# The first two batches of an attention opened inside the last frames of the feed-forward network before it

**Profile.** One profiled execution on the slowest core, in us unless ns is written; L12 is line 12 of the kernel. 1 busy time (PEld: TensorE's weight loads), 2 busy tenths in 40 slices (PEclk: granted clock), 3 DMA queues, 4 the chain that ended last, 5 costly groups with the idle time before them and its releaser, 6 DMA issues. The chain is left out here.

```text
span 2321.5 us, 34404 instructions
## 1 busy us (share of the span) xinstructions
PE 1886.8 (81%) x12909; PEld 866.4 (37%) x12909; DVE 1277.3 (55%) x2906; ACT 1048.8 (45%) x1768; POOL 744.9 (32%) x820
## 2 busy tenths in 40 slices
PE   1788888735465999898899999589999986899998
PEld 0233233224342555454444444323233323444443
DVE  0666566457743666665111011089899944677663
ACT  0266555612111555555322222148888873444432
POOL 2366666544532222220101000123322204544320
PEclk9799889968775999999899999769999997999999
DMA  8223342000004322340000000222342201000000
GB/s 193 55 56 65 72 84 56 1 0 1 0 11 97 68 56 57 84 83 2 1 0 0 0 1 0 51 61 56 72 93 57 56 10 38 1 5 10 5 5 14
DMA packets 70270, 91.58 MB, mean 39 GB/s; under 512 B 13228, under 2 KB 63773, under 8 KB 65229
## 3 DMA queue, kind: packets, MB, share of 16 engines
q1 hardware_dynamic: 64536, 84.42, 17.5%
q10 hardware_dynamic: 5568, 4.96, 0.7%
HBM read 49.10 MB, written 39.85 MB: 38 GB/s over the span
## 5 line engine op out<-in xcount | busy, mean ns | idle before, releaser
L578 DVE TENSOR_REDUCE mx<-ps 128x1 f32<-128x512 f32 (+3 forms) x1536 | 756.5, 549 | 340.4 <-PE ps L287 146.9
L487 ACT ACTIVATE Pr<-ps 128x1024 f32<-128x1024 f32 (+3 forms) x512 | 354.8, 704 | 264.8 <-PE ps L263 144.9
L281 PE MATMUL ps<-Kst,Qst 63*128 63x512 bf16 (+3 forms) x1024 | 267.7, 330 | 65.5 <-DMA Kst<-parts_scratch 40.0
L258 PE MATMUL ps<-Qst,Kst 64*128 64x512 bf16 (+3 forms) x1024 | 256.8, 325 | 52.0 <-issue 32.9
L480 ACT ACTIVATE Pr<-ps 128x512 f32<-128x512 f32 x512 | 274.7, 601 | 50.1 <-PE ps L316 44.7
L301 PE MATMUL ps<-Pr,V 128*32 128x512 f32 (+3 forms) x2048 | 209.5, 483 | 30.1 <-ACT ctxU L493 24.9
L328 PE MATMUL ps<-Kst,Qst 63*128 63x512 bf16 x512 | 168.0, 404 | 25.8 <-DMA Kst<-parts_scratch 20.0
L2548 POOL TENSOR_TENSOR ve<-mv,eps 128x4 f32<-128x4 f32 x41 | 8.2, 199 | 539.7 <-DVE mv L2537 539.5
L258 PEld LDWEIGHTS ps<-Qst,Kst 64*128 64x128 bf16 x1024 | 75.6, 95 | 261.9 <-ACT Pr L487 137.9
L342 PE MATMUL ps<-Pr,V 128*32 128x256 f32 x2048 | 165.1, 395 | 8.6 <-ACT ctxU L493 7.7
L1233 DVE SCALAR_TENSOR_TENSOR f_shared<-ps,w_L_s_w,f_own 128x512 f32<-128x512 f32 x32 | 23.4, 748 | 263.9 <-ACT f_own L1195 231.5
(11 more groups left out here) (302 smaller groups left out, 3387.5 us busy)
## 6 DMA issues: line engine op xcount, KB each, us to landing
Qst<-parts_scratch SPq DMA_DIRECT2D x48, 384.0 KB, 5.4
Kst<-parts_scratch SPq DMA_DIRECT2D x48, 384.0 KB, 8.3
parts_scratch<-qpart SPq DMA_DIRECT2D x48, 192.0 KB, 2.7
parts_scratch<-kpart SPq DMA_DIRECT2D x48, 192.0 KB, 2.7
parts_scratch<-qpart SPq DMA_DIRECT2D x48, 128.0 KB, 2.6
parts_scratch<-kpart SPq DMA_DIRECT2D x48, 128.0 KB, 2.7
parts_scratch<-qpart SPq DMA_DIRECT2D x48, 64.0 KB, 2.3
parts_scratch<-kpart SPq DMA_DIRECT2D x48, 64.0 KB, 2.3
```

Of the source, the lines that this page charges most:

```text
L258: mm = pe.matmul(out, k.Kst[rows, b.par, 2 * q + tile, P * jt:P * jt + P], k.Qst[rows, b.par, 2 * q + tile, T - W:T], start=True, stop=not ...
L281: mm = pe.matmul(ps[:, 4 + a, lo:lo + W], k.Qst[rows, n.par, pair, P * it:P * it + P], k.Kst[rows, n.par, pair, 0:W], start=True, stop=not ...
L487: act.activation(k.Pr[:, g % 2, 2 * tile:2 * tile + 2, 0:W], ps[:, 2 * tile:2 * tile + 2, 0:W], ACT.Exp).then_inc(self.s_exp.sem, 1)
L578: dve.tensor_reduce(k.mx[:, half, at:at + 1], ps[:, bank, lo:lo + W], AX_X, ALU.max, negate=True).then_inc(self.s_max.sem, 1)
```

**Old kernel.**

| what | value |
|---|---|
| time, median of 3 runs | 2322.84 us (2321.91 to 2326.98) |
| profiled execution | 2323.32 us, span 2321.5 us |
| TensorE (PE) busy | 1886.8 us, 81% |
| VectorE (DVE) busy | 1277.3 us, 55% |
| ScalarE (ACT) busy | 1048.8 us, 45% |
| GpSimd (POOL) busy | 744.9 us, 32% |
| 464.00 to 685.20 us (fp4 FFN) | PE 109.92, DVE 147.44, POOL 105.10 us busy |
| 1102.00 to 1483.00 us (ternary FFN) | PE 344.35, DVE 40.59 us busy |

**Computes.**

```python
x = x + _L0_attn_ref(_layernorm(x), ...)   # 16 heads of 8, block mask, biases
x = x + _L0_ffn_ref(_layernorm(x), ...)    # fp4(x) @ fp4(w), silu(gate) * up, fp4(h) @ fp4(w_down)
x = x + _L1_attn_ref(_layernorm(x), ...)   # W + 2 A B for q, k, v; ALiBi, causal
x = x + _L1_ffn_ref(_layernorm(x), ...)    # ternary 128 -> 512 -> 512 -> 512 -> 128
x = x + _L2_attn_ref(_layernorm(x), ...)   # full softmax, no output projection
...
```

**Patch.** Batch 0 of the alibi and of the full attention is projected and split inside the last two frames of the FFN before it: on TensorE between products of the FFN, the split on VectorE. Batch 1 is turned and projected to q and k in the FFN's last frame; its split runs on GpSimd in frame -1. SyncE no longer waits for the FFN's end before it moves parts and stacks of these attentions. In the first attention, frame -1 projects both batches, with batch 0 split on VectorE and its Q stack read before the k parts are written. In the fp4 FFN, gates are taken two frames ahead, into four gate tiles, and the order of VectorE and GpSimd within a frame changes. In the block and alibi attentions the order of the scores, the fills for the maxima and the context product within a slot changes. The LoRA fold moves into the fp4 FFN as well.

```diff
+def projecting(f, s, opened):
+    if f.c == -1 and opened:
+        return f.plus(NB + 2), 0
+    if f.c == -1 and 11 <= s <= 13:
+        return f.plus(2), s - 9
+    if f.c != 0 and 2 <= s <= 4:
+        return f.plus(1), s
+    return f.plus(NB + 1), 0
+
...
+    def open_turn(self, pe, n, bank):
+        pe.wait_ge(self.s_xn.sem, self.s_xn.at(n))
+        self.k.transpose4(pe, bank, self.k.xn[:, n.par, :]).then_inc(self.s_xnT_ps.sem, 1)
+
+    def open_queries(self, pe, n, bank):
+        pe.wait_ge(self.s_xnT.sem, self.s_xnT.at(n))
+        pe.matmul(bank, self.w["q"], self.k.xnT[:, :], start=True, stop=True).then_inc(self.s_q_ps.sem, 1)
+
+    def open_keys(self, pe, n, bank):
+        pe.wait_ge(self.s_q.sem, self.s_q.at(n))
+        pe.matmul(bank, self.w["k"], self.k.xnT[:, :], start=True, stop=True).then_inc(self.s_k_ps.sem, 1)
+
+    def open_values(self, pe, n, bank):
+        pe.wait_ge(self.s_k.sem, self.s_k.at(n))
+        for t in range(NT):
+            mm = pe.matmul(bank[:, P * t:P * t + P], self.k.xnT[:, P * t:P * t + P], self.w["v"],
+                           start=True, stop=True)
+        mm.then_inc(self.s_v_ps.sem, 1)
+
+    def open_turned(self, act, n, bank):
+        act.wait_ge(self.s_xnT_ps.sem, self.s_xnT_ps.at(n))
+        act.wait_ge(self.s_v_ps.sem, self.s_v_ps.at(n.plus(-1)))
+        act.activation(self.k.xnT[:, :], bank, ACT.Copy).then_inc(self.s_xnT.sem, 1)
+
+    def opened_queries(self, act, n, bank):
+        act.wait_ge(self.s_q_ps.sem, self.s_q_ps.at(n))
+        act.wait_ge(self.s_split.sem, self.s_split.at(n.plus(-1), 4))
+        act.activation(self.k.qf[:, :], bank, ACT.Copy, scale=1.0 / math.sqrt(DH)).then_inc(self.s_q.sem, 1)
+
+    def opened_keys(self, act, n, bank):
+        act.wait_ge(self.s_k_ps.sem, self.s_k_ps.at(n))
+        act.wait_ge(self.s_split.sem, self.s_split.at(n.plus(-1), 8))
+        act.activation(self.k.kf[:, :], bank, ACT.Copy).then_inc(self.s_k.sem, 1)
+
+    def opened_values(self, act, n, bank):
+        act.wait_ge(self.s_v_ps.sem, self.s_v_ps.at(n))
+        act.wait_ge(self.s_pv.sem, self.s_pv.at(n.plus(-2)))
+        act.activation(self.k.V[:, n.par].rearrange("p t h e -> p (t h) e")[:, :, 0:DH],
+                       bank.rearrange("p (a d) -> p a d", d=DH), ACT.Copy).then_inc(self.s_v.sem, 1)
+
+    def open_split(self, dve):
+        k, n = self.k, N(None, 0)
+        for j, (arrived, src, part, out) in enumerate(((self.s_q, k.qf, k.qpart, self.s_q_out),
+                                                       (self.s_k, k.kf, k.kpart, self.s_k_out))):
+            at = 4 * j
+            dve.wait_ge(arrived.sem, arrived.at(n))
+            dve.wait_ge(out.sem, out.at(n.plus(-1)))
+            dve.wait_ge(self.s_split.sem, self.s_split.at(n, at))
+            dve.tensor_copy(part[:, 0, :], src[:, :]).then_inc(self.s_split.sem, 1)
+            dve.wait_ge(self.s_split.sem, self.s_split.at(n, at + 1))
+            dve.tensor_tensor(k.rest[:, :], src[:, :], part[:, 0, :], ALU.subtract).then_inc(self.s_split.sem, 1)
+            dve.wait_ge(self.s_split.sem, self.s_split.at(n, at + 2))
+            dve.tensor_copy(part[:, 1, :], k.rest[:, :]).then_inc(self.s_split.sem, 1)
+            dve.wait_ge(self.s_split.sem, self.s_split.at(n, at + 3))
+            dve.tensor_tensor(part[:, 2, :], k.rest[:, :], part[:, 1, :], ALU.subtract)\
+               .then_inc(self.s_split.sem, 1)
...
-                    misc_step(f, s)
-                    continue
-                for tile in range(2):
-                    if b.valid():
-                        ready_t(b, g, tile)
-                    for a in range(2):
-                        if b.valid():
-                            score_t(b, g, tile, 1 - a)
-                        if mb.valid():
-                            scores(mb, c, 2 * tile + a)
-                    if tile == 0 and pb.valid():
-                        pv(pb, pg)
+                elif c % 2:
+                    odd(0, False)
+                    fill(0)
+                    fill(1)
+                    even(0, True)
+                    even(1, False)
+                    context(T - self.width(pg % NT), T)
+                    fill(2)
+                    odd(1, True)
+                    fill(3)
+                else:
+                    odd(0, False)
+                    even(0, True)
+                    fill(0)
+                    fill(1)
+                    odd(1, False)
+                    even(1, True)
+                    context(T - self.width(pg % NT), T)
                 misc_step(f, s)
...
+        if self.opened:
+            sp.wait_ge(self.s_x_done.sem, self.s_x_done.at(N(None, -1 - NB)))
+        else:
+            k.stage_starts(sp, self)
...
+                if s == (5 if f.c == -1 else 8) and nxt.valid():
+                    stack(nxt, 0)
                 if s == 8 and nxt.valid():
-                    stack(nxt, 0)
                     stack(nxt, 1)
...
+        scale = self.scale_of(n)
+
         if step == 0:
-            dve.wait_ge(self.s_y.sem, self.s_y.at(n.plus(-1)))
+            dve.wait_ge(self.s_y.sem, self.s_y.at(n.plus(-2)))
+            dve.wait_ge(self.s_v.sem, self.s_v.at(n.plus(-1)))
...
+        def gate(n, t):
+            if t == 0:
+                pe.wait_ge(self.s_xnT.sem, self.s_xnT.at(n))
+            pe.wait_ge(self.s_gate.sem, self.s_gate.at(n, t - 1))
+            pe.matmul(ps[:, self.GATE + t % 2, 0:self.HID], k.xT[:, n.par, P * t:P * t + P],
+                      self.wT[:, 0, 0:self.HID], start=True, stop=True).then_inc(self.s_gate_ps.sem, 1)
+
+        def up(n, t):
+            pe.wait_ge(self.s_h.sem, self.s_h.at(n, t - 1))
+            pe.matmul(ps[:, self.UP + t % 2, 0:self.HID], k.xT[:, n.par, P * t:P * t + P],
+                      self.wT[:, 1, 0:self.HID], start=True, stop=True).then_inc(self.s_up_ps.sem, 1)
+
+        def first(n):
+            turn(n)
+            gate(n, 0)
+            up(n, 0)
+            gate(n, 1)
+            up(n, 1)
+            gate(n, 2)
+            gate(n, 3)
+
+        def rest(n):
+            up(n, 2)
+            up(n, 3)
 
...
+                first(nxt)
+                rest(nxt)
+            if later.valid():
+                first(later)
+            if f.c == NB - 2:
+                after, n, bank = self.after, N(None, 0), ps[:, self.GATE, :]
+                pe.wait_ge(self.s_gate.sem, self.s_gate.at(nxt))
+                k.fold_tensor(pe, bank)
+                after.open_turn(pe, n, bank)
+                after.open_queries(pe, n, bank)
+                after.open_keys(pe, n, bank)
+                after.open_values(pe, n, bank)
             if f.valid():
                 down(f)
-            if two_ahead(f):
-                turn(later)
+            if later.valid():
+                rest(later)
+            if f.c == NB - 1:
+                after, n, bank = self.after, N(None, 1), ps[:, self.GATE, :]
+                pe.wait_ge(after.s_v.sem, after.s_v.at(N(None, 0)))
+                after.open_turn(pe, n, bank)
+                after.open_queries(pe, n, bank)
+                after.open_keys(pe, n, bank)
 
...
             if f.valid():
                 quantize(self.q_h, f, 0)
+            if f.c == NB - 1:
+                self.after.open_split(dve)
             k.norm_stats(dve, later, self)
+            if nxt.valid():
+                gated(nxt)
+            if f.c == NB - 2:
+                k.fold_vector(dve, ps[:, self.GATE, :])
+            if later.valid():
+                quantize(self.q_x, later, 0)
+                quantize(self.q_x, later, 1)
             if f.valid():
+                quantize(self.q_h, f, 1)
                 if f.c > 0:
                     add(f.plus(-1))
-                quantize(self.q_h, f, 1)
-            if two_ahead(f):
-                quantize(self.q_x, later, 0)
-            if nxt.valid():
-                gated(nxt)
-            if two_ahead(f):
-                quantize(self.q_x, later, 1)
 
...
-                square(f, self.h1, self.hidden[0], self.s_h, banks(f, 1), self.s_a_ps)
-                square(f, self.h2, self.hidden[1], self.s_a, banks(f, 2), self.s_b_ps)
+                square(f, self.h1, self.hidden[0], self.s_h, banks(f, 1), self.s_a_ps,
+                       {2: (after.open_values, 0, 4)} if f.c == NB - 1 else {})
+                square(f, self.h2, self.hidden[1], self.s_a, banks(f, 2), self.s_b_ps,
+                       {NB - 2: {0: (after.open_turn, 0, 4), 1: (after.open_queries, 0, 4),
+                                 2: (after.open_keys, 0, 4)},
+                        NB - 1: {0: (after.open_turn, 1, 0), 1: (after.open_queries, 1, 0),
+                                 2: (after.open_keys, 1, 0)}}.get(f.c, {}))
             else:
                 turn(nxt)
             if nxt.valid():
+                if f.c == NB - 2:
+                    pe.wait_ge(after.s_k.sem, after.s_k.at(N(None, 0)))
                 up(nxt)
...
```

(66 more changed lines are left out.)

161 lines of the change are left out of this document (95 added, 66 removed).

**Effect.** Faster: a run takes 4.0% less time than it did.

The changed kernel takes 2230.36 us (median of four runs, 2223.39 to 2239.15), against 2322.38 us before: ratio 0.9603, 95% interval 0.9558 to 0.9648. Measured a second time it takes 2229.25 us (five runs, 2227.02 to 2231.20), ratio 0.9597, interval 0.9579 to 0.9616. There are two traces of it, the first of a run at the upper end (span 2237.4 us), the second nearer the middle (2229.4 us).

A forecast was written before the change was run, and what follows sets the result against it. The prediction took three serial stretches to set the time where the change acts. Its terms, 27 + 25 + 13 + 14 = 79 us, less 5 us for waits of the new order, made 74 us, giving 2249 us, range 2220 to 2284.

The forecast's parts named there:

- the two openings: Before the alibi and full attentions: starting the serial chain inside the FFN ahead gives back 27 us and 25 us net.
- What it cost the fp4 FFN: Last fp4 FFN frame before the alibi attention: the split on VectorE delays it by some 3 us.
- What it cost the ternary FFN: TensorE-limited ternary FFN: the opening's 8.15 us of TensorE work and some 5 us for the second batch come back inside it.
- Taking batch 1 out of frame 0: Frame 0 without the second projection: about 5 us in alibi; 8 us in first attention, with VectorE split and early Q stack.
- The fp4 frames: fp4 FFN: gates a frame earlier mostly remove VectorE's idle time; 23.7 us falls to 21.5 us a frame, some 14 us.
- the order of scores as nearly neutral: Score order in 256 slots: expected nearly neutral; as a risk, 105 us lost and 2349 us; slower overall had chance 0.05.

**Why the prediction was right in the total and wrong in its parts.**

The forecast was 2249 us, 74 us less than before; 92 us came. The direction and the main cause were right. That the total came as near is in part luck: of the prices that the moved work has, one was set too low and one too high, the frames of the fp4 FFN gave half of what was expected, and a term that was left out, the order of the scores, brought 18 us.

**Main cause: the two openings leave the path.** The forecast said that turn, projections, split, write-out and stacks of batch 0, 31.9 us before the alibi and 29.5 us before the full attention, would go into the FFN ahead. They did: 3.3 and 0.06 us are left, 58 of the 92 us. With the full attention's opening alone put back the kernel took 2257.1 us, with the alibi attention's alone 2246.9 us, against 2230 us.

**What it cost the fp4 FFN was too small.** The forecast gave the split on VectorE 3 us. With the opening taken out of the fp4 FFN its last frame fell from 29.84 to 22.45 us, so 7.4 us. The split stands ahead of the quantizing of h in VectorE's order and, with a norm behind it, held it for 5.3 us; the other 2 us came at the end of the frame, where the down products took 4.9 us at a granted clock of 0.59 instead of 3.0 us at 1.00. One of the split's subtractions took 2.95 us, from 651.33 us on, beside a product of GpSimd that ran from 651.09 to 653.73 us; its twin took 0.69 us. The Trainium skill, page "SBUF — State Buffer", section "SBUF: two separate sides", says that a VectorE operation with two SBUF inputs and a GpSimd operation that reads SBUF exclude each other from a shared pair of ports, and that the one that starts first holds it for its whole instruction. The trace agrees: the subtraction, begun second, ended at 654.28 us, 0.55 us after GpSimd's product.

**What it cost the ternary FFN was too large.** The forecast took the opening's TensorE time at its own duration, 8.15 us and 5 us more, and added it to an FFN that TensorE bounds. The stage stayed at 359.9 and 359.6 us, but not because the work was free: the stage's low-clock time, in which TensorE's granted clock was at its lower level, fell from 32.5 to 21.5 us and hid the price. Windows view from first to last residual add of that stage, in the kernel before, in the kernel before with the new score order alone, which leaves this FFN as it was, and in the changed kernel (window, its length, then busy us and count of TensorE, PEld, VectorE, ScalarE and GpSimd, granted clock, DMA share, GB/s):

```profile
1180.12:1483.03 302.91, 276.94 (x787) 134.35 (x785) 28.08 (x71) 68.39 (x98) 27.83 (x31) 0.96 0.00 0
```
```profile
1169.31:1467.13 297.82, 271.85 (x787) 132.60 (x785) 28.09 (x71) 68.38 (x98) 27.84 (x31) 0.98 0.00 0
```
```profile
1131.09:1434.14 303.05, 277.06 (x811) 135.79 (x809) 33.73 (x87) 72.64 (x105) 31.04 (x35) 0.98 0.05 11
```

Between the first two only the clock differs: 10.2 us less of low clock make the stretch 5.1 us shorter. Between the last two the low-clock time is the same, 13.65 us each, and the 24 products more cost 5.2 us; with the opening taken out of the changed kernel's FFN the stretch took 297.8 us again. TensorE's idle time is 26.0 us in every row, so the copies and the split added nothing beyond TensorE's own work. That work is cheaper than forecast mainly because of the clock at which it runs. Timeline of the same projection, before and after:

```profile
1484.83 2.08 PE L369 MATMUL ps<-xnT,w_L_WqT 128*128 128x512 f32 x2 [0.82 <-ACT xnT L517]
```
```profile
1370.10 1.02 PE L213 MATMUL ps<-xnT,w_L_WqT 128*128 128x512 f32 x2
```

It took 2.08 us in the opening, where the granted clock was 0.51 (its lower level, 1.2 GHz, for most of it), and takes 1.02 us among the FFN's products at the upper level, 2.4 GHz.

**Taking batch 1 out of frame 0 was worth what was said, but for another reason in the first attention.** The forecast gave 8 us for the first attention, partly for the split on VectorE and the early Q stack, and 5 us for the alibi attention. With batch 1 projected in frame 0 again, block, alibi and full lost 6.5, 5.7 and 3.6 us up to their first residual add, and the kernel took 2243.6 us, 13 to 14 us more. The split and the Q stack brought nothing: the first score starts at 60.05 us instead of 59.78 us. SyncE's queue shows why, before and after:

```profile
40.42 3.98 SPq L751 DMA_DIRECT2D parts_scratch<-qpart  x6
45.12 3.84 SPq L756 DMA_DIRECT2D parts_scratch<-kpart  x6
49.06 0.99 SPq L768 DMA_DIRECT2D Qst<-parts_scratch  x2
50.63 0.77 SPq L768 DMA_DIRECT2D Kst<-parts_scratch  x2
```
```profile
38.60 3.99 SPq L883 DMA_DIRECT2D parts_scratch<-qpart  x6
44.31 0.81 SPq L900 DMA_DIRECT2D Qst<-parts_scratch  x2
45.17 4.46 SPq L888 DMA_DIRECT2D parts_scratch<-kpart  x6
53.08 0.78 SPq L900 DMA_DIRECT2D Kst<-parts_scratch  x2
```

The q parts leave 1.8 us earlier, but the Q stack, put ahead, waits for them to land and keeps the k parts, split by 41.37 us, behind it from 42.59 us, when the q parts are issued, to 45.17 us; the Kst stack goes out 2.45 us later than before.

**The fp4 frames: right mechanism, half the size.** 14 us were expected from 21.5 us a frame; the seven frames gave 10.9 us, but the two-ahead start took 2.7 us back, and the last frame, even with the opening taken out, was 1.7 us longer than before: 6.5 us are left. VectorE's waits for gates went, but a wait of 3.14 us for the up products stayed, since TensorE does them behind the down product of the batch before.

**The step that failed: the order of scores as nearly neutral.** The forecast said that the exponentials gate the same work either way, and weighed the new order only as a risk. The order alone, put into the kernel before, gave 2303.3 us against 2321.7 us, 18 us; the old order in the changed kernel cost 16 us. The forecast looked at the context product's busy time (209.5 us), and the row that it quoted had 30.1 us of idle time in front of it, which fell to 4.5 us. Yet that is not the gain: other waits took its place, and with the order alone TensorE idles 119.6 us in block and alibi where it had idled 120.3 us. What fell is its busy time, by 12.3 us, 7.1 us of it in the alibi attention at the same granted clock (0.92). There the score products of a slot got other neighbours. In the slots of 256 columns two products of equal width on opposite row halves now run together (two of 256 in 0.29 us, two of 512 in 0.39 us), where one of 256 had run beside one of 512, and the slot's scores keep TensorE busy for 0.95 instead of 1.21 us. The Trainium skill, page "TensorEngine Tiling (Array Packing)", section "Key Properties", says that tiles operate independently and can run matmuls in parallel; the pairs in the trace agree. Equal widths are not the whole cause: slots of 512 columns, paired evenly before too, also got shorter, 1.17 instead of 1.35 us, and those of 384 longer. In the slots of 512 and 256 the context product moved from between the scores to behind them as well, and no run tried the two apart. Most of the rest of the 18 us went with the clock. In the block attention the granted clock rose from 0.86 to 0.89; from first to last add TensorE was busy at the low clock for 8.6 us less, worth 4.3 us at half the speed, and its busy time fell by 3.5 us, no more than that. The ternary FFN, with its code unchanged, was 4.1 us shorter with 24.3 instead of 32.5 us of low clock. All six times with the new order alone (up to 2308.9 us) lie below all eleven of the kernel before (from 2316.6 us), so the gain is no chance of single executions; how the order leads to a higher clock stays open.

In sum, with the second trace: the openings give 58.1 us, less 7.4 us in the fp4 FFN's last frame and 5.2 us in the ternary FFN; batch 1 gives 15.8 us up to the first adds, and the fp4 frames 6.5 us. That makes 68 us of what the forecast put at 74 us, and with the order's 18 us 86 of 92 us. These terms come from different runs and overlap in what they owe to the clock, so the sum is no proof; the 6 us left are of the size of what 11 us less of low clock in the ternary FFN gave back.

**What to carry to other kernels.**

A serial opening of a stage that waits on a chain of engines and transfers can be started inside the stage before, even where TensorE bounds that stage: what it paid there was the work at the clock of a busy engine, 5.2 us, and not the 13 us that the forecast took from its duration between waits. Compare such stages at equal low-clock time, or the clock hides the price. Look for the place in each engine's order: the split with the norm behind it cost 7.4 us where VectorE's chain ends the stage, and nothing that shows in the FFN where VectorE had room. And read a reordering of TensorE's work by its busy time and by which products end up side by side, not only by its waits.

**What was not expected of the hardware.**

- A pair of score products on opposite row halves takes no longer than one: two of 512 columns take 0.39 us in the alibi attention, and one alone takes 0.39 us in the full attention.
- In the ternary FFN, with unchanged code, 10.2 us less of low clock made 303 us 5.1 us shorter.
- The same projection took 2.08 us in the opening and 1.02 us inside the FFN, at the two levels of the granted clock.
- With unchanged code, the block attention from first to last add took 321.9 us with 78.9 us of low clock and 312.6 us with 51.8 us, in two executions of the same kernel.
- Moving a transfer ahead in SyncE's order can delay what stands behind it by the landing that it waits for: k parts that were split already went out 2.6 us later, 0.8 us of it for the issue of the stack put ahead, in the first attention as in the alibi attention opened in frame -1.
